# Graph-attention and expert kernel on one core: bias as three bf16 rows, rings of three in the edge stage, x - 1 on ScalarE, front-stage remainders on VectorE

### What does this kernel compute?

```python
# 6250 nodes x 256, 200000 edges (src, dst sorted by dst), 16 attributes each
def gnn(x, src, dst, ea):                       # x is layer-normalised first
    x_l = x @ W_l + b_l ; x_r = x @ W_r + b_r   # 4 heads x 64
    e = leaky_relu(x_l[src] + x_r[dst] + ea @ W_e, 0.2)
    a = segment_softmax(sum(e * att, per head), dst)      # self loops included
    out = segment_sum(x_l[src] * a, dst) + x @ W_res + bias
    return elu(out)
x = x + gnn(layernorm(x), ...)
# then an expert layer: scalar graph attention over 131072 edges gives a score of
# each of 4 experts per node, the best two are mixed:
x = x + sum_e g_e * (gelu(layernorm(x) @ W1[e] + b1[e]) @ W2[e] + b2[e])
```

### What was edited?

The front stage adds the bias by one K=3 bf16 matmul of three rows (VectorE splits the bias, a DMA lays the parts on three partitions). The remainder subtractions move from GpSimd to VectorE, at the end of each `visit`. In the edge stage `stk` and `hot_t` get three buffers in place of two, and are waited for accordingly. In the stage after, `xx - 1` moves from GpSimd to ScalarE.

```diff
-        ones = s.sb("ones", [1, P])
+        bias3 = s.sb("bias3", [1, 3, WT], BF16)
+        biases = s.sb("biases", [3, WT], BF16)
+        ones = s.sb("ones", [3, P], BF16)
...
+            def rest(i):
+                v.wait_ge(ea_here[i % 2], 16 * (i // 2 + 1))
+                wait(v, seconds, i)
+                tt(ed[:, :], ea[:, i % 2, :], high(ea[:, i % 2, :]), ALU.subtract).then_inc(lefts, 1)
+                v.wait_ge(lefts, i + 1)
+                wait(v, cut_out[i % 2], 16 * (i // 2))
+                tt(cut[:, i % 2, 2, :], ed[:, :], high(ed[:, :]), ALU.subtract).then_inc(thirds, 1)
+
+            def x_rest(i):
+                v.wait_ge(evicted, 2 * i + 2)
+                wait(v, x_seconds, i)
+                tt(xd[:, :, :], o[:, i % 2, :, 0:D], high(o[:, i % 2, :, 0:D]), ALU.subtract).then_inc(x_lefts, 1)
+                v.wait_ge(x_lefts, i + 1)
+                tt(xr(pair(i), 2), xd[:, :, :], high(xd[:, :, :]), ALU.subtract).then_inc(x_thirds, 1)
+
             def visit(i):
                 normal(i)
                 if i + 1 < STEPS:
                     statistics(i + 1)
+                rest(i)
+                if i:
+                    x_rest(i - 1)
...
+                    step(v, nc.vector.tensor_copy(bias3[:, 0, :], high(bias[:, :])))
+                    step(v, tt(left_bias[:, :], bias[:, :], high(bias[:, :]), ALU.subtract))
+                    nc.vector.tensor_copy(bias3[:, 1, :], high(left_bias[:, :]))
+                    tt(bias3[:, 2, :], left_bias[:, :], high(left_bias[:, :]), ALU.subtract).then_inc(bias_split, 1)
...
+            x_rest(STEPS - 1)
...
-                    nc.tensor.matmul(bank, ones[:, :], bias[:, at], start=True, stop=False)
+                    nc.tensor.matmul(bank, ones[:, :], biases[:, at], start=True, stop=False)
...
-        @block.gpsimd
-        def _(pool):
-            tt = nc.gpsimd.tensor_tensor
-            for i in range(STEPS):
...
-                tt(xr(pair(i), 2), xd[:, :, :], high(xd[:, :, :]), ALU.subtract).then_inc(x_thirds, 1)
...
+            sp.wait_ge(bias_split, 1)
+            sp.dma_start(biases[:, :], bias3[:, :, :]).then_inc(bias_here, 16)
...
-        stk = s.sb("stk", [P, 2, BE], BF16)
-        hot_t = s.sb("hot_t", [P, 2, BE], BF16)
+        stk = s.sb("stk", [P, 3, BE], BF16)
+        hot_t = s.sb("hot_t", [P, 3, BE], BF16)
...
+        PLACES = [n % 3 for n in range(2 * PPS)]
+
+        def place(par, j):
+
+            return PLACES[PPS * par + j]
+
+        def freed_by(par, j, b):
+
+            n = PPS * par + j
+            ago = next(d for d in range(1, 2 * PPS) if PLACES[(n - d) % (2 * PPS)] == PLACES[n])
+            return half(multiplied, 2 * (j - ago) + 1, b)
...
             def low_hot(b, par, j):
 
-                g = slot(par, j)
+                g = place(par, j)
                 v.wait_ge(low_here[j], (b + 1) * 16)
-                wait(v, *half(multiplied, 2 * j - 3, b))
+                wait(v, *freed_by(par, j, b))
...
             def load_stack(b, par, j, at):
 
-                g = slot(par, j)
-                wait(sp, *half(multiplied, 2 * j - 3, b))
+                g = place(par, j)
+                wait(sp, *freed_by(par, j, b))
                 sp.sem_inc(ticks_sp, 1)
-                if j == 2:
+                if j == next(n for n in range(1, PPS) if place(par, n) == place(par, 0)):
                     sp.wait_ge(lin_first, b + 1)
...
+            step(v, nc.vector.memset(minus[:, :], -1.0))
...
-                pool.wait_ge(xx_here[i % R], 16 * (i // R + 1))
-                nc.gpsimd.tensor_scalar(xx[:, i % R, :, :], xx[:, i % R, :, :], -1.0, None, ALU.add).then_inc(lowered, 1)
...
+            def lower(i):
+                act.wait_ge(xx_here[i % R], 16 * (i // R + 1))
+                nc.scalar.activation(xx[:, i % R, :, :], xx[:, i % R, :, :], ACT.Identity, bias=minus[:, 0:1])\
+                    .then_inc(lowered, 1)
+
             weigh(0)
+            lower(0)
             for i in range(STEPS + LATE + 1):
                 if i + 1 < STEPS:
                     weigh(i + 1)
+                    lower(i + 1)
```

More of the change, by code:

```diff
@@ L142, in front @@
         bias = s.sb("bias", [1, WT])
-        ones = s.sb("ones", [1, P])
+        left_bias = s.sb("left_bias", [1, WT])
+        bias3 = s.sb("bias3", [1, 3, WT], BF16)
+        biases = s.sb("biases", [3, WT], BF16)
+        ones = s.sb("ones", [3, P], BF16)
         att = s.sb("att", [P, D])
@@ L167, in front @@
             s.sem(n) for n in ("rows_ready", "crossed", "lifted", "cols_ready", "returned", "taken", "listed"))
-        consts, dests, ident_here, eps_set, low, low_out = (
-            s.sem(n) for n in ("consts", "dests", "ident_here", "eps_set", "low", "low_out"))
+        consts, dests, ident_here, eps_set, low, low_out, bias_split, bias_here = (
+            s.sem(n) for n in ("consts", "dests", "ident_here", "eps_set", "low", "low_out", "bias_split", "bias_here"))
         stats, aggr, rooted, inverted, normed, turned, copied, products, evicted = (
@@ L362, in _ @@
             pe.wait_ge(chain, marks["lined"])
+            pe.wait_ge(bias_here, 16)
             for i in range(EARLY):
@@ L1158, in linear @@
                 to = (2 * q + t) * H
-                return nc.tensor.matmul(pl[:, to:to + H], stk[:, slot(par, q // 2), at:at + P], we[:, D:WL],
+                return nc.tensor.matmul(pl[:, to:to + H], stk[:, place(par, q // 2), at:at + P], we[:, D:WL],
                                         start=True, stop=True)
@@ L1390, in nodes_after @@
         eps = s.sb("eps", [P, 1])
+        minus = s.sb("minus", [P, 1])
         tab = s.sb("tab", [P, 2, 2, TW])
```

### Where does the old version spend its time?

The page is one execution under the profiler, slowest core; times in us unless marked ns, Lnnn a source line. Parts: engine busy times, 40 slices in busy tenths (PEclk is TensorE's granted clock), DMA queues, the critical chain, the costliest instruction groups (busy, mean ns, idle before and its releaser), DMA issues. The chain is left out here.

```text
span 5417.6 us, 76249 instructions
## 1 busy us (share of the span) xinstructions
PE 3362.9 (62%) x17766; PEld 2489.8 (46%) x17767; DVE 3637.0 (67%) x8271; ACT 2352.5 (43%) x8913; POOL 3359.0 (62%) x3149
## 2 busy tenths in 40 slices
PE   6774377777777777777777777534565555546430
PEld 2332255555555555555555555424454444545330
DVE  9787588888888888888888888588122222222228
ACT  2331166666666666666666666616121212112100
POOL 3332466666666666666666666257677777777760
PEclk8776688988888888888988888765777777878755
DMA  4332565555555565666555555356211121212155
GB/s 141 109 109 76 111 154 154 155 155 150 153 152 156 154 156 153 154 153 154 154 151 150 154 155 154 77 140 177 64 40 38 37 41 37 41 33 43 35 154 166
DMA packets 568230, 641.33 MB, mean 118 GB/s; under 512 B 170899, under 2 KB 492358, under 8 KB 568007
## 3 DMA queue, kind: packets, MB, share of 16 engines
q1 hardware_dynamic: 406295, 350.18, 23.1%
q0 software_dynamic: 124224, 251.64, 20.9%
q10 hardware_dynamic: 37488, 37.50, 2.1%
HBM read 485.78 MB, written 153.20 MB: 118 GB/s over the span
## 5 line engine op out<-in xcount | busy, mean ns | idle before, releaser
L1143 POOL DMA_INDIRECT gnn_row<-xlx,gnn_rec x1764 | 1888.6, 1071 | 1025.3 <-issue 676.2
L1293 ACT ACTIVATE gnn_row<-gnn_row 128x64 f32<-128x64 f32 x7056 | 1726.8, 343 | 0.0
L1957 POOL DMA_INDIRECT gate_tg<-tab,gate_idx x1075 | 1053.6, 980 | 329.0 <-issue 327.4
L1200 PE MATMUL gnn_pa<-gnn_row,gnn_hot 128*128 128x281 f32 x3528 | 1032.2, 440 | 25.6 <-ACT gnn_row L1293 18.9
L1999 PE MATMUL gate_pU<-xr_ab,gate_w 128*128 x1600 | 419.3, 422 | 622.6 <-ACT gate_hid L2049 601.2
L1200 PEld LDWEIGHTS gnn_pa<-gnn_row,gnn_hot 128*128 128x128 f32 x3528 | 705.0, 211 | 208.7 <-ACT gnn_row L1293 32.0
L1186 PE MATMUL gnn_pz<-xr_ab,gnn_hot_t 128*128 x3528 | 756.1, 300 | 0.0
L1999 PEld LDWEIGHTS gate_pU<-xr_ab,gate_w 128*128 128x128 f32 x1600 | 341.5, 215 | 688.1 <-ACT gate_hid L2049 610.9
L861 DVE TENSOR_TENSOR gnn_z<-gnn_pz,gnn_row 128x512 f32<-128x512 f32 x882 | 598.1, 678 | 0.1
L866 DVE SCALAR_TENSOR_TENSOR gnn_z<-gnn_z,gnn_att 128x512 f32<-128x512 f32 x882 | 596.7, 677 | 0.0
L871 DVE TENSOR_REDUCE gnn_lg<-gnn_z 128x8 f32<-128x512 f32 x882 | 592.8, 672 | 0.0
(11 more groups left out here) (382 smaller groups left out, 4483.4 us busy)
## 6 DMA issues: line engine op xcount, KB each, us to landing
acc<-gnn_cur SPq DMA_DIRECT2D x441, 140.5 KB, 4.3
gnn_low<-g_low SPq DMA_DIRECT2D x441, 128.0 KB, 4.4
gnn_stk<-stack SPq DMA_DIRECT2D x441, 96.0 KB
gnn_row<-xlx,gnn_rec POOLq DMA_INDIRECT x1764
z<-gate_z ACTq DMA_DIRECT2D x100, 256.0 KB, 2.2
mix_z<-z SPq DMA_DIRECT2D x100, 256.0 KB, 6.9
stack<-front_cut SPq DMA_DIRECT2D x25, 768.0 KB, 4.6
gate_tg<-tab,gate_idx POOLq DMA_INDIRECT x1075
```

What stands on the lines that cost most here:

```text
L1143: pool.indirect_dma_start(out=row[:, S * par + G * j + t, 0:WL], out_offset=None, in_=xlx_d, in_offset=bass.IndirectOffsetOnAxis(ap=rec[:, ...
L1200: last = nc.tensor.matmul(pa[g][:, 0:RW], hot[:, g, t, :], row[:, S * par + G * j + t, :], start=(t == 0), stop=(t == G - 1))
L1293: last = nc.scalar.activation(row[:, at, cols], row[:, at, cols], ACT.Copy, scale=row[:, at, D + h:D + h + 1])
L1957: pool.indirect_dma_start(out=tg[:, u, w * TW:(w + 1) * TW], out_offset=None, in_=tab_d, in_offset=bass.IndirectOffsetOnAxis(ap=idx[:, u, ...
```

### What were the times without the change?

| quantity | value |
|---|---|
| median of 3 runs | 5440.33 us (5419.65 to 5441.33) |
| profiled execution, own time / span | 5419.47 us / 5417.6 us |
| busy over the span: PE, DVE, ACT, POOL | 3362.9 (62%), 3637.0 (67%), 2352.5 (43%), 3359.0 (62%) us |
| busy within 900 to 3500 us (2600 us of the edge stage): PE, DVE, ACT, POOL | 1900.8, 2240.2, 1658.0, 1682.3 us |
| granted TensorE clock within 900 to 3500 us | 0.88 |
| busy within 200 to 500 us (front stage): PE, DVE, ACT, POOL | 213.3, 251.3, 88.8, 101.3 us |

### Did it help?

Change in run time: -5.4%.

The changed kernel took 5136.98 us (median of 4 runs, 5136.80 to 5139.72); the kernel before, run on the same chips, took 5434.03 us (5419.65 to 5441.33). The ratio is 0.9458, 95% interval 0.9435 to 0.9480: 297 us faster, 283 to 307 us by the interval. The predicted 5250 us was 113 us too slow; the range, 5120 to 5390, holds the time, 17 us from its lower end.

The account below looks back on a forecast made before the run. VectorE was taken to bound the edge and front stages, with GpSimd a near second bound in the edge stage. 5440 - 140 (edge) - 40 (front) - 10 (stage after) = 5250 us, range 5120 to 5390.

Parts of the forecast that it names:

- All three terms of the sum: Whole kernel: gains of 140 us in the edge stage, 40 us in the front stage, 10 us in the stage after.
- Edge stage, predicted 140 us: Edge stage: third buffers remove VectorE's 191 us wait at `hot_t`, part returns, three quarters kept, about 140 us.
- the discount: Edge stage: only three quarters of 191 us kept, because GpSimd is nearly full and TensorE's sums still hold VectorE.
- GpSimd becomes a near second bound: Edge stage: GpSimd's gathers, 1682 us busy and 605 us at issue, fill 2287 of 2600 us.
- TensorE's sums still hold VectorE: Edge stage: VectorE goes on waiting for TensorE's sums, so part of the 191 us returns; no size of its own.
- Front stage, predicted 40 us: Front stage: cheaper bias matmul and added work fill some of VectorE's 48 us wait; about 40 us with smaller operations' contention.
- contention and added work nearly cancel: Front stage: near 100 us of GpSimd contention on sort operations goes, moved subtractions add 97 us to VectorE.
- fill some of the 48 us: Front stage: cheaper bias matmul and added work in visits take up part of VectorE's 48 us wait for TensorE.
- Node stage, predicted 10 us: Stage after: `join` falls by up to 35 us, but ScalarE nearly becomes the bound, so 10 us kept.
- The pessimistic way: Edge waits only move, front pays 97 us for contention worth half; near 5480 us; slower by over 0.5% given 0.05.
- 683 ns where GpSimd runs nothing: Front stage: uncontended 128x512 sort operation time, against 1051 ns beside GpSimd; base for contention and added-work estimates.

### Why was the prediction right in direction and too small in size?

The main cause of the measured outcome, 297 us, is the edge stage's third buffers for the attribute block and for the one-hot matrix: alone they made the kernel 170 us faster (ratio 0.9682, interval 0.9658 to 0.9706) and the edge stage 177 us shorter, as in the changed kernel. The front stage gave 74 us, the node stage 19 us. All three terms of the sum were too small, and so the time came out 17 us from the fast end of the predicted range.

**Edge stage, predicted 140 us, measured about 180 us: the mechanism was right, the term too small.** The prediction took the 191 us in which VectorE waits at the one-hot matrix within 2600 us of the stage, and kept three quarters as the gain of the whole stage, in which that wait is 208 us. Between the first weighting and the last store VectorE's busy time hardly changed (2441.9 to 2428.6 us); its idle time fell from 394 us (of 2836) to 226 us (of 2655), and the wait at the one-hot matrix from 207.8 to 26.7 us. At the sums 38 us more were saved, and small new waits took back somewhat more than that. The failed step is the discount: "GpSimd becomes a near second bound", reckoned from 1682 us busy plus 605 us at "issue". That left 313 of 2600 us, more than the 191 us to be gained, so the reckoning itself gave no ground for a cut. In the changed kernel GpSimd runs its gathers at the same 1.07 us each, only closer together: 1808 us busy and 600 us at issue in 2600 us, and it still waits 132 us for its buffers. VectorE is 92% busy and waits for gathered rows 0.8 us between the first and the last store of `acc`, so GpSimd was not yet in the way. The other reason for the discount, that TensorE's sums still hold VectorE, named a wait that stayed (139 us before, 101 us after) but did not grow.

**That both rings were needed was not foreseen.** The prediction had the one third buffer for both and did not ask what each is worth. With three buffers for the attribute block alone the edge stage became 59 us shorter, with three one-hot buffers alone 81 us, with both 177 us. The two-buffer rule makes VectorE wait, before it forms a pair's one-hot matrix, for the half that TensorE does after the half VectorE is at; it makes the load wait for the same event, and TensorE for the load. With the load alone mended VectorE still waited 142 us of 2300 at the one-hot matrix (169 us before); with that alone mended TensorE still waited 163 us for the load (174 us before), and VectorE's waits at the sums rose from 117 to 155 us. So neither wait is mostly the other's echo. Why both together bring 37 us more than the two sums (60 us by the medians of the whole kernel) is not shown. TensorE's granted clock is a rival to a chain of waits: it was 0.87 in the edge stage of the kernel before and with three attribute buffers alone, 0.89 with three one-hot buffers alone, 0.91 with both and 0.92 in the changed kernel, and the mean one-hot matmul took 299, 302, 292, 287 and 286 ns. No run holds one of the two fixed.

**Front stage, predicted 40 us, measured 74 us.** That contention and added work nearly cancel was right, and nearly to the size: the 272 sort operations lost 90.9 us (278.1 to 187.2 us; the predicted 100 us took the 1051 ns of one line of 136 for both, and the other was at 994), other operations of the stage about 13 us more, and the moved subtractions cost 95.2 us. VectorE's busy time to the end of the sort fell by 13 us (414.3 to 401.1; these rows give about 9, since the records of neighbouring operations overlap a little and the last subtractions lie behind the sort). The mis-sized term is the wait for TensorE: "fill some of the 48 us". All 48.1 us went, and 7.7 us of other waits with it. Either part cuts into it: the subtractions, moved alone, fill it (but add 31.5 us of waits of their own, stage 45 us shorter); the bias rows alone bring it to 19.0 us (stage 34 us shorter). Another 8 us came at the stage's end, where VectorE waited 10.0 us at the barrier and now 2.3 us. Kernels with an unchanged front stage reach its end at 528.7 to 545.3 us, so each of these lengths is good to some 10 us.

**Node stage, predicted 10 us, measured 19 us**, 18 us in the one run with `xx - 1` alone moved to ScalarE. `join`, VectorE's last addition of a step, fell by 1.4 us (2098 to 704 ns, 35 us in 25 steps), as expected, and about half of it was kept: VectorE's wait for ScalarE's exponential rose from 10 to 25 us.

The sum of the three terms was 190 us, the stages gave 276 us, and the rest of the difference to 297 us is the 6 us behind them, which came in both kernels with `xx - 1` on ScalarE and whose cause is open, and the profiled execution's distance from its median. The pessimistic way, that the edge stage's waits only move and that the contention was worth half of its 100 us, did not happen. The reading "683 ns where GpSimd runs nothing" was loose too: that row has one operand in PSUM, and it stays at 673 to 689 ns whether GpSimd runs or not (12 of its 18 operations on the two lines start inside a GpSimd operation); the right base, the median of the stretched row itself, was 685 ns, so the number held by luck.

### What carries over to other kernels?

Where two engines and a DMA hand a ring of two buffers round, find which event frees the buffer and whether it lies behind the point its writer has reached; if it does, that wait is a third buffer's to remove. Here a third buffer for both members brought 177 us, of a wait of 208, and for one member only 59 or 81 us. Work moved to the bounding engine can be free if its old place stretched that engine's instructions for about as long: compare the mean with the median of the same row, here 1051 and 685 ns. An engine that looks nearly full because its rows show a fixed gap between instructions should be held against its work per unit before a gain is cut on its account.

### What did the runs show of the hardware?

GpSimd's operations do not slow VectorE's a little, they hold single ones back. A stretch of the kernel before (start us, duration us, engine, line, operation):

```profile
108.98 1.29 POOL L461 TENSOR_TENSOR front_xd<-front_o 128x512 f32<-128x512 f32 x1 [9.10 <-ACT front_o L409]
109.41 1.41 DVE L228 TENSOR_TENSOR front_rows<-front_rows 128x512 f32<-128x512 f32 x1
110.35 1.37 POOL L463 TENSOR_TENSOR xr_c<-front_xd 128x512 bf16<-128x512 f32 x1
110.75 1.52 DVE L229 TENSOR_TENSOR front_rows<-front_rows 128x512 f32<-128x512 f32 x1
111.68 2.33 POOL L455 TENSOR_TENSOR front_ed<-front_ea 128x1024 f32<-128x1024 f32 x1
112.30 2.26 DVE L228 TENSOR_TENSOR front_rows<-front_rows 128x512 f32<-128x512 f32 x1
114.10 2.22 POOL L458 TENSOR_TENSOR front_cut<-front_ed 128x1024 bf16<-128x1024 f32 x1
114.49 2.38 DVE L229 TENSOR_TENSOR front_rows<-front_rows 128x512 f32<-128x512 f32 x1
```

Each sort operation (0.69 us by itself) that starts inside a GpSimd operation ends some 0.5 us after that one: 109.41 us, ended at 110.82, after 110.27. In numbers, GpSimd's 100 subtractions (172 us busy) cost VectorE about 104 us. The operation with one operand in PSUM was never stretched (673 to 689 ns, with 12 of 18 starting inside a GpSimd operation). One SBUF operand alone did not protect: VectorE's normalising multiply (`front_y`, a TENSOR_SCALAR with one tensor in SBUF) took 0.74 us a pair with GpSimd idle and 1.58 to 2.71 us where it met a GpSimd subtraction. The Trainium skill, page "SBUF — State Buffer", section "Who interferes with whom", states that a VectorE instruction with two SBUF inputs contends with a GpSimd instruction that reads SBUF, that the shared port pair is an exclusive lock on which issue order decides who blocks, and that an instruction with at most one SBUF input does not contend, outside the 2-port perf modes. The sort rows agree on all three; for the stretched `front_y` no run here shows its mode.

In the node stage of the kernel before, one `join` outwaits two GpSimd operations in a row; so do 20 of its 25:

```profile
3698.40 1.96 POOL L1664 TENSOR_SCALAR after_xx<-after_xx 128x512 f32<-128x512 f32 x1
...
3699.70 2.46 DVE L1540 SCALAR_TENSOR_TENSOR after_x<-after_o,after_r 128x512 f32<-128x512 f32 x1 [0.45 <-ACT after_o L1697]
3700.34 1.27 POOL L1667 TENSOR_TENSOR after_t<-after_t,after_res 128x512 f32<-128x512 f32 x1
```

The first GpSimd operation ends at 3700.36 us, the second at 3701.61, and `join` at 3702.16, 0.55 us later. So the price was not the 0.66 us left of the first, but 1.77 us over the 0.69 us of its own. In the changed kernel, without the first, the addition starts earlier than `join`: 13 joins start within its last 0.2 us and take 0.69 to 0.75 us, 11 meet no GpSimd arithmetic at all, and one starts well inside it and takes 1.12 us. The addition has become longer, 1516 ns in place of 1256 on average; where it starts inside a two-input VectorE operation it waits in its turn (one at 3433.76 us, inside `after_r`, 3433.66 to 3434.34 us, took 1.70 us).

The edge stage's length went from 2801.7 to 2831.0 us in kernels whose edge code is that of the kernel before (2815.3 us): a side effect of this size on an untouched stage should not be given a cause.
